# Preparing ternary weights and angles earlier, and copying shifts on ScalarE, in a two-layer decoder

## The diff under test

The weights, positions and frequencies are loaded in self attention. ScalarE sums the sizes of the weights in its first two tiles, TensorE spreads the sums with tile 5, and VectorE makes the first ternary matrix ahead of the first mask and the second in three pieces behind the first three masks. The feed-forward keeps only the row work; it takes the row factor per half, and puts the lower parts of the first two rows of the batch ahead of the second half's quantising, those of the last two behind the first quantised tile. In memory attention the count of turns stands ahead of the first lower rows. The output bias is added tile by tile on GpSimd. In the stream ScalarE makes the copies `flat` and `shift_all`.

```diff
 # self attention
+sp.dma_start(kept["where"][:], a["positions"][0]).then_inc(places_loaded, 16)
+sp.dma_start(kept["freq"][:], a["c_cross_freq"].partition_broadcast(P)).then_inc(places_loaded, 16)
+sp.dma_start(raw_fc.rearrange("p (c n) -> p c n", c=DC), w["fc"].rearrange("(c p) n -> p c n", p=P)).then_inc(fc_loaded, 16)
+sp.dma_start(raw_proj.rearrange("p (c n) -> p c n", c=FC), w["proj"].rearrange("(c p) n -> p c n", p=P)).then_inc(proj_loaded, 16)
...
-gp.wait_ge(late_loaded, 32)
-nc.gpsimd.tensor_tensor(x[:], x[:], bcast(b_o[:], 1, TILES), ALU.add).then_inc(bias_added, 1)
+    if t == 0:
+        gp.wait_ge(late_loaded, 32)
+        gp.wait_ge(xn_ready, TILES)
+    nc.gpsimd.tensor_tensor(x[:, t, :], x[:, t, :], b_o[:], ALU.add).then_inc(bias_added, 1)
...
+ve.wait_ge(places_loaded, 32)
+ve.wait_ge(fc_spread, 1)
+link(nc.vector.tensor_scalar(fc_per[:], const["fc_mean"][:], 1e-6, None, ALU.add))
+link(nc.vector.reciprocal(fc_per[:], fc_per[:]))
+tern_fc = const["tern_fc"][:].rearrange("p c n -> p (c n)")
+nc.vector.tensor_scalar(below, raw_fc, fc_per[:, 0:1], -0.5, ALU.mult, ALU.is_lt)
+link(nc.vector.tensor_scalar(tern_fc, raw_fc, fc_per[:, 0:1], 0.5, ALU.mult, ALU.is_gt))
+link(nc.vector.tensor_tensor(tern_fc, tern_fc, below, ALU.subtract))
...
 for k in range(UNITS_SELF + GROUPS):
     if k < UNITS_SELF:
         mask(k)
+    if k < 3:
+        ternary_step(k)
...
     if t + 1 < TILES:
         take_values(t + 1)
         deviate(t + 1)
+    if t == 0:
+        ac.wait_ge(fc_loaded, 16)
+        nc.scalar.activation(below, raw_fc, ACT.Abs, accum_out=fc_size[:, 0:1]).then_inc(fc_summed, 1)
+    if t == 1:
+        ac.wait_ge(proj_loaded, 16)
+        ac.wait_ge(fc_summed, 1)
+        nc.scalar.activation(below, raw_proj, ACT.Abs, accum_out=fc_size[:, 1:2]).then_inc(fc_summed, 1)
     copy_turned(t)
 # memory attention, VectorE
+angle, turns = kept["angle"][:], kept["sin"][:]
+link(count_turns(link, nc.vector, angle, turns, kept["where_f"][:], kept["where"][:], kept["freq"][:]))
 lower_rows(0)
...
     rest(t, 0)
     rest(t, 1)
-    if t == 0:
-        ve.wait_ge(small, 32)
-        link(count_turns(link, nc.vector, angle, turns, kept["where_f"][:], kept["where"][:], kept["freq"][:]))
 # feed-forward, VectorE
     link(nc.vector.tensor_reduce(top[:, 0, some], rows[:, some, :], AX_X, ALU.max, apply_absolute_value=True))
+    nc.vector.tensor_scalar(up_size[:, some], top[:, 0, some], const["fc_mean"][:, 0:1], 1.0 / 128.0, ALU.mult, ALU.mult)
+    if s == 1:
+        lower_rows(0)
+        lower_rows(1)
     link(nc.vector.reciprocal(top[:, 1, some], top[:, 0, some]))
...
-ternary(0).then_inc(fc_ready, 1)
...
-ternary(1).then_inc(proj_ready, 1)
...
 quantise(0)
+lower_rows(2)
+lower_rows(3)
 vary(0)
 # feed-forward, ScalarE
-for t in range(2):
-    gelu(t)
-    centre(t)
-    square(t)
+high_rows(0)
+high_rows(1)
+gelu(0)
+centre(0)
+high_rows(2)
+high_rows(3)
+square(0)
+gelu(1)
+centre(1)
+square(1)
 # stream, ScalarE
+def spread_shift(item):
+    kind, g, n = item
+    ac.wait_ge(side_ready, side_at[item] + 1)
+    if kind == "turn":
+        nc.scalar.copy(flat[:], ps[0:8, 6, 0:P]).then_inc(side_taken, 1)
+    else:
+        if g >= 2:
+            ac.wait_ge(lowered_ready, STEPS * (g - 1))
+        nc.scalar.copy(shift_all[:, g % 2, n * HALF:(n + 1) * HALF], ps[:, 6, :]).then_inc(side_taken, 1)
...
     for u in turns_in(slot):
         high(u)
+    for item in sides_in(slot):
+        if item[0] != "sum":
+            spread_shift(item)
 # stream, VectorE
-    if kind == "turn":
-        nc.vector.tensor_copy(flat[:], ps[0:8, 6, 0:P]).then_inc(side_taken, 1)
-    elif kind == "spread":
-        nc.vector.tensor_copy(shift_all[:, g % 2, n * HALF:(n + 1) * HALF], ps[:, 6, :]).then_inc(side_taken, 1)
```

More of the change, by code:

```diff
@@ L94, in bcast, with self_attention @@
     return ap.unsqueeze(axis).to_broadcast(shape)
-def self_attention(nc, x, const, w):
+def self_attention(nc, x, const, a, w, kept):
     with Stage(nc, "self") as st:
@@ L145, in self_attention @@
         bias_added, zeroed, ident_ready = sem("bias_added"), sem("zeroed"), sem("ident_ready")
+        raw_fc = sm[:].rearrange("p u i n -> p (u i n)")[:, 0:DC * FF]
+        below = xn[:].rearrange("p t d -> p (t d)")
+        raw_proj = att[:].rearrange("p g n -> p (g n)")
+        all_ones = sb("all_ones", [P, P])
+        fc_size = sb("fc_size", [P, 2])
+        fc_per = sb("fc_per", [P, 2])
+        proj_loaded, proj_step = sem("proj_loaded"), sem("proj_step")
+        places_loaded = sem("places_loaded")
+        fc_loaded, fc_summed, fc_spread = sem("fc_loaded"), sem("fc_summed"), sem("fc_spread")
         dve_step, rs_ready, rs_done = sem("dve_step"), sem("rs_ready"), sem("rs_done")
@@ L215, in _ @@
                 nc.vector.memset(ones[:, 2 * HD0:], 0.0)
+                nc.vector.memset(all_ones[:], 1.0)
                 link(nc.vector.memset(one_row[:], 0.0))
@@ L296, in normalise @@
                     ve.wait_ge(pv_done, u + 1)
+                    if u == 0:
+                        ve.wait_ge(proj_step, 3)
                     link(nc.vector.reciprocal(inv[:], ps[:, 3, P:2 * P]))
@@ L303, in add_out @@
                     if b == 0:
-                        ve.wait_ge(bias_added, 1)
+                        ve.wait_ge(bias_added, TILES)
                     nc.vector.tensor_tensor(x[:, QT * b:QT * (b + 1), :], x[:, QT * b:QT * (b + 1), :],
@@ L311, in _, with ternary_step @@
                 ve.wait_ge(late_loaded, 32)
+                def ternary_step(k):
+                    tern_proj = const["tern_proj"][:].rearrange("p c n -> p (c n)")
+                    if k == 0:
+                        ins = nc.vector.tensor_scalar(below, raw_proj, fc_per[:, 1:2], -0.5, ALU.mult, ALU.is_lt)
+                    elif k == 1:
+                        ins = nc.vector.tensor_scalar(tern_proj, raw_proj, fc_per[:, 1:2], 0.5, ALU.mult, ALU.is_gt)
+                    else:
+                        ve.wait_ge(proj_step, 2)
+                        ins = nc.vector.tensor_tensor(tern_proj, tern_proj, below, ALU.subtract)
+                    ins.then_inc(proj_step, 1)
                 for k in range(UNITS_SELF + GROUPS):
@@ L358, in take_values, with spread_size @@
                     nc.scalar.copy(v[:, HD0 + t * HEADS * PAD:HD0 + (t + 1) * HEADS * PAD].rearrange("p (h d) -> p h d", h=HEADS)[:, :, 0:HD0], ps[:, 6 + t % 2, 0:DM].rearrange("p (h d) -> p h d", h=HEADS)).then_inc(v_taken, 1)
+                def spread_size():
+                    ac.wait_ge(qkv_ready, 6)
+                    nc.scalar.activation(const["proj_unit"][:], ps[:, 7, DM + 1:DM + 2], ACT.Identity, scale=1.0 / (128.0 * FF * DM))
+                    nc.scalar.activation(const["fc_mean"][:], ps[:, 7, DM:DM + 2], ACT.Identity, scale=1.0 / (FF * DM)).then_inc(fc_spread, 1)
                 ac.wait_ge(zeroed, 2)
@@ L363, in _ @@
                 for t in range(TILES):
+                    if t + 1 == 5:
+                        spread_size()
                     if t + 1 < TILES:
@@ L366, in _ @@
                         deviate(t + 1)
+                    if t == 0:
+                        ac.wait_ge(fc_loaded, 16)
+                        nc.scalar.activation(below, raw_fc, ACT.Abs,
+                                             accum_out=fc_size[:, 0:1]).then_inc(fc_summed, 1)
+                    if t == 1:
+                        ac.wait_ge(proj_loaded, 16)
+                        ac.wait_ge(fc_summed, 1)
+                        nc.scalar.activation(below, raw_proj, ACT.Abs, accum_out=fc_size[:, 1:2]).then_inc(fc_summed, 1)
                     copy_turned(t)
@@ L402, in project @@
                     tok = slice(t * P, (t + 1) * P)
+                    if t == 5:
+                        pe.wait_ge(fc_summed, 2)
+                        nc.tensor.matmul(ps[:, 7, DM:DM + 2], all_ones[:], fc_size[:], start=True, stop=True)
                     for dst, src, wt, bias in ((ps[:, 4 + t % 2, 0:DM], qin_t, w_qk[:, :, 0:DM], b_qk[:, 0:DM]),
@@ L551, in memory_attention @@
         turned, pt_hi, pt_lo, pv_done, added = sem("turned"), sem("pt_hi"), sem("pt_lo"), sem("pv_done"), sem("added")
-        small, gains_loaded = sem("small"), sem("gains_loaded")
+        gains_loaded = sem("gains_loaded")
         piece_loaded, piece_hi, piece_lo = sem("piece_loaded"), sem("piece_hi"), sem("piece_lo")
@@ L616, in _ @@
                     sp.dma_start(flags[:, row], a["mask_BxS2_bk0"][row].partition_broadcast(P)).then_inc(mask_loaded, 16)
-                sp.dma_start(kept["where"][:], a["positions"][0]).then_inc(small, 16)
-                sp.dma_start(kept["freq"][:], a["c_cross_freq"].partition_broadcast(P)).then_inc(small, 16)
                 plain_row(0)
@@ L715, in piece_rest @@
                     nc.vector.tensor_tensor(piece_part(i, 1), piece_raw(i), piece_part(i, 0), ALU.subtract).then_inc(piece_lo, 1)
-                angle, turns = kept["angle"][:], kept["sin"][:]
                 mask(0)
```

(62 more changed lines are left out.)

4 lines of the change are left out of this document (1 added, 3 removed).

## The computation

```python
def ternarize_weights(w):
    gamma = jnp.mean(jnp.abs(w))
    return jnp.sign(jnp.round(w / (gamma + EPS))) * gamma

def bitlinear(x, w):
    x_hat = absmax_quant(layer_norm(x))
    return jnp.einsum('bsd,od->bso', x_hat, ternarize_weights(w))
```

## Where the time went without the edit

| | |
|---|---|
| median of 3 runs | 1757.14 us (1755.56 to 1759.44) |
| profiled execution | 1759.77 us, span 1758.0 us |
| whole span, busy share | PE 89%, DVE 76%, ACT 45%, POOL 65% |

### Its profile

How to read it: one execution, slowest core, us unless ns; L and a number is a source line. 1 busy time by engine, 2 the same in 40 slices (tenths; PEclk the granted TensorE clock), 3 DMA queues, 4 the chain that set the end, 5 groups by cost and what they waited for, 6 DMA issues and landing times. The chain is left out here.

```text
span 1758.0 us, 26829 instructions
## 1 busy us (share of the span) xinstructions
PE 1565.3 (89%) x8570; PEld 913.2 (52%) x8690; DVE 1341.7 (76%) x2686; ACT 793.7 (45%) x1926; POOL 1137.9 (65%) x1062
## 2 busy tenths in 40 slices
PE   6697695767779999999999999999999999999987
PEld 5476463533434555555455555455555555554454
DVE  7675777878787888788687877968878787786564
ACT  3463564652435444443544444354544444433352
POOL 1462560132558799787779977777997877866642
PEclk9799898879899999999999999999999999999999
DMA  2001721010100000100000100000000000000010
GB/s 71 1 2 49 263 87 48 1 69 0 50 1 13 1 13 1 51 1 1 1 1 1 38 1 1 1 1 1 1 19 1 1 1 1 1 1 1 0 55 25
DMA packets 28498, 38.54 MB, mean 22 GB/s; under 512 B 4804, under 2 KB 24776, under 8 KB 28360
## 3 DMA queue, kind: packets, MB, share of 16 engines
q1 hardware_dynamic: 28360, 36.82, 6.2%
HBM read 35.76 MB, written 1.05 MB: 21 GB/s over the span
## 5 line engine op out<-in xcount | busy, mean ns | idle before, releaser
L2088 POOL TENSOR_TENSOR stream_acc<-stream_acc,stream_p 128x512 f32<-128x512 f32 x448 | 574.0, 1287 | 182.2 <-ACT stream_p L1989 181.1
L1989 ACT ACTIVATE stream_p<-stream_lowered 128x512 f32<-128x512 f32 (+1 forms) x480 | 302.6, 631 | 633.0 <-DVE stream_lowered L2151 603.7
L1924 PE MATMUL stream_banks<-stream_p,stream_v 128*128 128x512 f32 (+1 forms) x960 | 491.6, 594 | 5.5 <-ACT stream_p L1989 5.5
L2151 DVE TENSOR_TENSOR stream_lowered<-stream_banks,stream_shift_all 128x512 f32<-128x512 f32 (+1 forms) x480 | 329.1, 686 | 102.2 <-PE stream_banks L1911 88.9
L2158 DVE TENSOR_REDUCE stream_tops<-stream_banks 128x1 f32<-128x512 f32 (+1 forms) x512 | 324.4, 636 | 92.8 <-PE stream_banks L1897 82.7
L1924 PEld LDWEIGHTS stream_banks<-stream_p,stream_v 128*128 128x128 f32 (+1 forms) x960 | 182.7, 191 | 76.9 <-ACT stream_p L1989 8.0
L1897 PE MATMUL stream_banks<-stream_k_t_hi,stream_q_t_hi 128*128 128x512 bf16 (+1 forms) x468 | 166.8, 357 | 20.3 <-DVE stream_tops L2158 20.1
L1911 PE MATMUL stream_banks<-stream_q_t_lo,stream_k_t_hi 128*128 128x512 bf16 (+1 forms) x474 | 180.3, 380 | 3.0 <-issue 0.2
L1911 PE MATMUL stream_banks<-stream_q_t_hi,stream_k_t_lo 128*128 128x512 bf16 (+1 forms) x480 | 182.6, 380 | 0.3
L1911 PE MATMUL stream_banks<-stream_q_t_hi,stream_k_t_hi 128*128 128x512 bf16 (+1 forms) x427 | 163.2, 382 | 1.3 <-DVE stream_tops L2158 0.8
L2095 POOL TENSOR_TENSOR stream_by_cos<-stream_by_cos,stream_by_sin 128x256 f32<-128x256 f32 x192 | 133.8, 719 | 35.3 <-DVE stream_by_sin L2184 35.1
(11 more groups left out here) (425 smaller groups left out, 2892.5 us busy)
## 6 DMA issues: line engine op xcount, KB each, us to landing
memory_raw_t<-in_ctx_t SPq DMA_DIRECT2D x4, 1601.0 KB, 8.1
row_ctx_t<-in_ctx_t SPq DMA_DIRECT2D x4, 1601.0 KB, 7.3
memory_raw<-in_ctx SPq DMA_DIRECT2D x4, 1536.0 KB
early_raw<-in_L_xattn_Wq SPq DMA_DIRECT2D x4, 512.0 KB, 3.9
stream_raw_o<-in_L_xattn_Wo SPq DMA_DIRECT2D x4, 512.0 KB, 3.9
moe_raw_up<-in_L_ffn_wi SPq DMA_DIRECT2D x6, 256.0 KB, 4.3
model_x<-in_x SPq DMA_DIRECT2D x1, 1024.0 KB, 5.5
ffn_raw_fc<-in_L_ffn_w_fc SPq DMA_DIRECT2D x1, 1024.0 KB, 4.9
```

The lines of the kernel that those rows point to most:

```text
L1924: nc.tensor.matmul(ps[:, 2 + n, :], v[0:r, g % 2, t, :], p32[0:r, step % 4, :], start=(t == 0), stop=(t == KT - 1)).then_inc(weighed, 1)
L1989: nc.scalar.activation(p32[0:r, step % 4, :], lowered[0:r, step % 3, :], ACT.Exp, scale=SCALE).then_inc(p32_ready, 1)
L2088: nc.gpsimd.tensor_tensor(acc[0:r, g % 2, cols], acc[0:r, g % 2, cols], p32[0:r, step % 4, :], ALU.add).then_inc(acc_ready, 1)
L2151: nc.vector.tensor_tensor(lowered[0:r, step % 3, :], ps[0:r, step % 2, :], shift_all[0:r, g % 2, n * HALF:(n + 1) * HALF], ALU.add).then_i ...
```

## On the chip

About level: a run takes 0.42% less time than it did.

| | before | after |
|---|---|---|
| median of 10 runs each | 1758.24 us (1755.56 to 1763.52) | 1750.83 us (1747.43 to 1753.95) |
| ratio, 95% interval | | 0.9958 (0.9948 to 0.9968) |
| profiled execution | 1759.77 us, span 1758.0 us | 1747.43 us, span 1745.6 us |

The change makes the kernel 0.42% faster, 7.4 us (5.6 to 9.1).

What follows compares the result with a forecast made beforehand. Short VectorE chains set the pace before the stream; in it TensorE is busy 1148.72 of 1200 us. 1757.1 + 1 (self attention) - 5 (memory attention) - 5.5 (feed-forward) - 4 (stream) = about 1743.5 us, range 1734 to 1751.

Steps and rivals of the forecast that it cites:

- was to lose 1 us: Self attention: ternary matrices fill VectorE's idle around the masks, sums of sizes fit ScalarE's idle; 1 us of loss allowed.
- is worth nothing: Self attention: adding the output bias tile by tile was counted at nothing in the forecast.
- priced at 1.23 us: Self attention: third VectorE step of the first ternary matrix, after two of 1.28 us, nearly free in 6.61 us idle.
- 5 us of the 8.1: Memory attention: count of turns moved into 3.97 us of idle ahead of the first lower rows; 5 us gain counted.
- an overrun at the stage's head: Memory attention: the head may overrun its gap, one reason to count 5 us and not 8.1.
- GpSimd and the transfers: Memory attention: GpSimd and the second row's transfers may bound the next tile, another reason to count 5 of 8.1 us.
- 6.6 us earlier: Feed-forward: lower rows start at about 290.1 us, not 296.73, after the second reduction and one small product; gain 5.5 us.
- 1 us given back: Feed-forward: about 1 us of the 6.6 goes back to the later row copies between the first tiles.
- 4 us of 22: Stream: 32 shift copies of 0.69 us leave VectorE for ScalarE, idle half the time; 4 us gain counted.
- The rival: Stream: ScalarE's copies delay exponentials at 16 group ends, 22 us onto the path, about 1765 us; chance of slower 0.03.

## Looking back

### Why the prediction was right in direction and about twice too large

**Main cause of the outcome.** The kernel became 7.4 us faster (5.6 to 9.1), and the largest single part of that is that counting the turns of the angles left its place ahead of the second mask of memory attention. With that one part put back, and everything else of the change kept, the kernel took 1758.36 us, ratio 0.9993 (0.9982 to 1.0004) to the kernel before, where the whole change has 0.9958: the gain was gone, 6.2 us by the ratios. What the feed-forward (4.6 us) and the stream (1 to 4 us) win besides is largely eaten by self attention, which was to lose 1 us and loses about 4.6. That loss is 3.6 of the 6.2 us by which the gain fell short of the 13.6 that were forecast.

The forecast of 1743.5 us was 7.3 us too low, and the median of 1750.83 us lies only 0.2 us inside the range that was named, 1734 to 1751. The direction, and the terms of memory attention, feed-forward and stream, rest on mechanisms that the runs bear out; that the median still fell inside the range is luck.

**Self attention: the step that failed.** The prediction said that the output bias added tile by tile "is worth nothing" and allowed 1 us for the ternary work. The allowance was about right: without the bias, self attention takes 145.5 us from its first rotation product, 144.3 before the change, 1.2 us more, and the first mask stands at its old distance of 52.4 us although a whole ternary matrix is now made ahead of it. The bias was mis-sized. In the kernel before it was one GpSimd operation of 4.51 us (69.89 to 74.40), and it fell into the 6.61 us in which VectorE sat idle before the first mask. Cut into tiles, each piece of 0.91 us runs beside the second subtraction of VectorE's rotation, which then takes 0.948 us and not 0.414. VectorE sets the pace of these tiles, so seven of eight put 0.53 us each on the path: 3.7 us. Leaving the addition out altogether brought the time to 1746.67 us, 4 to 5 us below the changed kernel, self attention from 149.0 to 145.5 us, and the subtraction back to 0.414. Adding it whole again, behind the last tile, gained nothing (1751.27 us): the idle there is now taken by the ternary matrix, whose second operation took 5.53 us beside GpSimd's 5.49.

The hint stood in the trace of before: the first subtraction of the same rotation, beside GpSimd's padding product, took 0.90 us, and its twin beside nothing 0.41. The prediction looked at whether VectorE had work added, and not at what GpSimd would now do beside it.

A smaller miss in the same stage: the third ternary step was priced at 1.23 us, from the rows of the feed-forward of before, and takes 2.29, also while GpSimd stands idle (74.08 to 76.37 us), now that its subtrahend is an f32 tile. The Trainium skill, page "VectorE: DVE Perf Modes", section "Mode 2×_1P — pack two bf16 into one 32-bit read", asks for 16-bit types for two results a cycle; the trace agrees, 2.29 us with the f32 subtrahend against 1.23 in f16. For the second matrix this step makes the fourth mask 0.8 us late, which the fifth has made up. What stays is the 1.2 us of the sixth mask: GpSimd's subtraction beside this step takes 3.87 us, 1.90 before, and ScalarE and TensorE wait behind it. This chain is read from the trace; no run took the step away.

**Memory attention: the gain and its cause were right, the limit behind it was another.** The forecast was 5 us of the 8.1 by which the second mask was late. The stage became 5.1 us shorter, and 6.3 longer again with the count of turns put back alone. The counting operation needs 0.66 us where it stands now. Ahead of the second mask it took 6.58 us both in the kernel before (195.68 to 202.26, GpSimd's subtraction from 195.21 to 201.74) and with the count put back (200.83 to 207.41, GpSimd's from 200.37 to 206.91): in both it ended about half a microsecond after GpSimd did, so the row reads as waiting, not as slow work. The whole 8.1 could not come back: the second mask now waits 4.66 us for TensorE. On ScalarE the first tile's exponential starts only at 189.81 us, 3.8 us after the first mask starts, behind a row copy of 2.96 us, which itself waited 4.16 us for its transfer, and a table load of 1.28. TensorE waits 5.70 us for it, and then works on the second tile's scores at the lower of its two clock levels (1.2 GHz): the granted clock reads 0.50 from 191.6 to 196 us and 0.56 to 197.5, where in the kernel before it had returned to 0.90 to 1.00 from 191.6 us on. The prediction had named an overrun at the stage's head, GpSimd and the transfers as what would keep the rest; the head did not overrun (the first lower rows start 8.4 us into the stage in both kernels), and neither the table load nor the clock was among its terms.

The Trainium skill, page "SBUF — State Buffer", section "SBUF: two separate sides", has VectorE and GpSimd hold a shared pair of ports by an exclusive lock, for a whole instruction, against the other one. The trace agrees in all three places: 6.58 us against 0.66, 5.53 against 1.27, 0.948 against 0.414, and each time the held operation ends 0.3 to 1.1 us after GpSimd's, somewhat less than it takes undisturbed.

**Feed-forward: right.** The lower rows were to start 6.6 us earlier, with 1 us given back. They start 6.5 us earlier in the stage, and 4.6 remain at its end, so 1.9 are given back; the term was 0.9 us too large. With the first lower rows behind the second half's quantising they start 2.2 us later and the stage is 2.4 longer, about half of the 4.6; the other half, the sizes and matrices moved out of the stage, was not undone by itself.

**Stream: right as far as the runs can tell.** The forecast was 4 us of 22, since VectorE mostly waits for TensorE there. The copies alone on ScalarE, in the kernel before, gave 1754.89 us against 1757.85, ratio 0.9978: 3.9 us (1.9 to 5.6) by the ratio, 3.0 by the medians. Taken back out of the changed kernel they cost only 1 to 2 us (1752.69 us). On ScalarE they relieve VectorE of 19.5 us of work, and it waits 21.6 us more. The rival, that ScalarE's copies hold up the exponentials at the group ends and bring the time to 1765 us, fell: both kernels with the copies on ScalarE are the faster of their pair.

**The sum.** With the measured terms it is 4.6 - 5.1 - 4.6 - 4, about 9 us less; with the 1 to 2 us that the copies are worth inside the changed kernel it is 6 to 7. Measured are 7.4 (5.6 to 9.1), between the two. How far the parts add stays open, as single executions of a kernel spread over 5 to 12 us.

### What to carry to other kernels

Before work is placed on GpSimd, look at what VectorE runs at that moment: two engines that look independent can hold each other up, and a VectorE operation begun beside a GpSimd operation may last until that one ends. Where an operation takes many times what its like of the same shape takes (here 6.58 us against 0.66), look for a GpSimd row that ends just before it, and try it away from there first. An idle gap can be sold only once: the gap that took the ternary matrix had been the place in which a GpSimd operation cost nothing.

### What was not expected of the hardware

The hold works both ways. GpSimd's bias pieces took 0.91 us beside the subtractions, where an eighth of the whole addition of before is 0.56 (4.51 / 8), and the last piece, beside two ternary operations, 1.71. During the second tile's rotation the piece ended 0.58 us after the first subtraction did (28.08 to 28.66), and the last piece 0.59 us after the first ternary operation (72.37 to 72.96): the two engines took turns. So the ternary work also delays GpSimd, 3.87 us for a subtraction that takes 1.90 otherwise.

The first rotation product of self attention starts between 20.3 and 23.2 us, with the same rows and products to be made ahead of it. TensorE's first group of four query products took 2.05 us in the profile of before and 1.15 in that of after; the granted clock reads 1.00 in both stretches, the higher of its two levels. Both speeds occur with either kernel's start of the stage: of the eight profiles, the three that start the rotation by 20.6 us have 1.10 to 1.15 us there, the five that start it from 22.4 us on have 2.04 to 2.05. The ratio, 1.8, is near that of the two levels; whether the clock's reading is at fault there or something else slows the products stays open. It moved 2.4 us between the two profiles, enough to hide half of what self attention lost.
